# Turning attention probabilities by DMA instead of on TensorE, with the order of the work rearranged around it

### What does this kernel compute?

```python
def ada_rms(x, t, w, tw):
    n = x * rsqrt(mean(square(x), axis=-1, keepdims=True) + EPS)
    return n * (w * (1.0 + t @ tw.T))[:, None, :]

h = ada_rms(x, time_emb, ln1_w, ln1_tw)
q, k, v = h @ Wq.T, h @ Wk.T, h @ Wv.T          # 8, 1 and 1 heads of 32
q, k = apply_rope(q, pos_ids), apply_rope(k, pos_ids)
attn = softmax(q @ k.T / sqrt(32), axis=-1)
x = x + (attn @ v) @ Wo.T
h = ada_rms(x, time_emb, ln2_w, ln2_tw)
return x + (silu(h @ Wg.T) * (h @ Wu.T)) @ Wd.T
```

### Which lines change?

The exponentials stay in SBUF, where ScalarE writes their 16-bit high part and GpSimd (VectorE before) the low part; both go into the storage of the adaptive-norm weights, which are no longer needed. SyncE issues DMA transposes, four for a sequence (two halves of four heads, high and low), into `pT_hi` and `pT_lo`. TensorE's iteration begins with the context. The inputs of sequences 4 to 15 come in two loads right behind the weights, in place of twelve issued in step with their landing. The pieces of the MLP and the work of the other engines are put in another order. The stores share SyncE's program with the transposes.

```diff
-SPARE = dict(before_qk=18, before_scores=3, between_halves=6, after_probs=4, after_context=1, ...)
-PIECES = (((0, 0, 0, 0, 2, 1, 2, 4), (0, 2, 1, 1, 1, 1, 1, 4)), ((1, 1, 1, 1, 0, 2, 2, 5), (0, 2, 1, 1, 1, 1, 1, 4)),
-          ((1, 1, 1, 1, 0, 2, 2, 5), (0, 2, 3, 0, 2, 0, 5, 0)))
+SPARE = dict(before_qk=18, before_scores=3, after_context=1, after_qk=1, after_turn=1, after_out=3)
+PIECES = (((0, 0, 0, 2, 0, 7), (2, 0, 0, 2, 1, 6)), ((1, 1, 0, 2, 0, 9), (2, 0, 0, 2, 1, 6)), ((1, 1, 0, 2, 0, 9), (2, 3, 0, 2, 0, 5)))
...
+        p_parts = tw_sb[:].rearrange("p n c h -> p (n c h)").bitcast(F16).rearrange("p (l h t) -> p l h t", l=2, t=S)
+        p_hi, p_lo = p_parts[:, 0], p_parts[:, 1]
...
-            with sp.Fori(2, G) as g:
-                sp.wait_ge(ld_xT, 16 * g)
-                sp.wait_ge(ld_x, 16 * g)
-                load_group(g)
+            rest = slice(4, B)
+            sp.dma_start(xT_sb[:, rest], xT[:, rest]).then_inc(ld_rest, 16)
+            sp.dma_start(x_sb[:, rest], x[:, rest]).then_inc(ld_rest, 16)
+
+            def turn_probs(t):
+                for i in range(2):
+                    half = slice(HH * i, HH * i + HH)
+                    wait(sp, ctx_mm, 2 * (t - 1) + i + 1)
+                    wait(sp, p_hi_done, 2 * t + i + 1)
+                    sp.dma_start_transpose(pT_hi[:, half], p_hi[:, half].rearrange("p h t -> p (h t)")).then_inc(p_turned[i], 16)
+                    wait(sp, p_lo_done, 2 * t + i + 1)
+                    sp.dma_start_transpose(pT_lo[:, half], p_lo[:, half].rearrange("p h t -> p (h t)")).then_inc(p_turned[i], 16)
...
# GpSimd
+            def p_low(t, i):
+                half = slice(HH * i, HH * i + HH)
+                wait(pool, p_hi_done, 2 * t + i + 1)
+                wait(pool, p_turned[i], 32 * t)
+                nc.gpsimd.tensor_tensor(p_lo[:, half], probs[:, half], p_hi[:, half], ALU.subtract).then_inc(p_lo_done, 1)
...
                     if mid:
                         split_v(t + 1)
+                        p_low(t + 1, 0)
+                        p_low(t + 1, 1)
...
# ScalarE
             def p_high(t, i):
-                wait(act, p_turned, 2 * t + i + 1)
-                wait(act, ctx_mm, 2 * (t - 1) + i + 1)
-                nc.scalar.activation(pT_hi[:, HH * i:HH * i + HH], (bank_b, bank_a)[i][:].rearrange("p (h t) -> p h t", t=S),
-                                     ACT.Copy).then_inc(p_hi_done, 1)
+                half = slice(HH * i, HH * i + HH)
+                wait(act, exp_done, 2 * t + i + 1)
+                wait(act, p_turned[i], 32 * t)
+                nc.scalar.activation(p_hi[:, half], probs[:, half], ACT.Copy).then_inc(p_hi_done, 1)
...
                     if mid:
-                        exps(t + 1, 0)
+                        for i in range(2):
+                            exps(t + 1, i)
+                            p_high(t + 1, i)
                     if not (m is None and s == 1):
                         square2(t, s)
+                    if more:
+                        qkv_out(t + 2, s)
...
# TensorE
             def context(t):
                 wait(pe, v_done, t + 1)
                 for i in range(2):
-                    wait(pe, p_lo_done, 2 * t + i + 1)
+                    wait(pe, p_turned[i], 32 * (t + 1))
...
-                    turn_probs(t, not mid, spare)
-                    if spare:
-                        keep_warm(SPARE["after_probs"])
+                    context(t)
                     mlp(next(n))
-                    if s == 0 and tail is not None:
-                        turn_x2(t - 1, 1, NPAIR * (tail + 1))
-                    mlp(next(n))
-                    if s == 1 and m is not None:
+                    if s == 0 and m is not None:
+                        turn_x2(t - 1, 1, None if tail is None else NPAIR * (tail + 1))
+                    elif m is not None:
                         turn_x2(t - 1, 0, NPAIR * m + 2)
-                    context(t)
...
-                    mlp(next(n))
                     if mid:
                         turn_qk(t + 1)
...
# VectorE
-                    p_low(t, 0)
-                    p_low(t, 1)
```

More of the change, by code:

```diff
@@ L61 @@
 TAIL = 4
-SPARE = dict(before_qk=18, before_scores=3, between_halves=6, after_probs=4, after_context=1, after_qk=1, after_turn=1, after_out=3)
-PIECES = (((0, 0, 0, 0, 2, 1, 2, 4), (0, 2, 1, 1, 1, 1, 1, 4)), ((1, 1, 1, 1, 0, 2, 2, 5), (0, 2, 1, 1, 1, 1, 1, 4)),
-          ((1, 1, 1, 1, 0, 2, 2, 5), (0, 2, 3, 0, 2, 0, 5, 0)))
+SPARE = dict(before_qk=18, before_scores=3, after_context=1, after_qk=1, after_turn=1, after_out=3)
+PIECES = (((0, 0, 0, 2, 0, 7), (2, 0, 0, 2, 1, 6)), ((1, 1, 0, 2, 0, 9), (2, 0, 0, 2, 1, 6)), ((1, 1, 0, 2, 0, 9), (2, 3, 0, 2, 0, 5)))
 ROUND = 1.5 * 2.0**23
@@ L137, in layer_kernel @@
             sem(n) for n in ("ld_xT", "ld_x", "ld_cond", "ld_tw2", "ld_wqkv", "ld_rope", "ld_ident"))
+        ld_rest = sem("ld_rest")
         ld_wo, ld_wgu, ld_wd, stored = sem("ld_wo"), sem("ld_wgu"), sem("ld_wd"), sem("stored")
@@ L150, in layer_kernel @@
         k_turned, q_turned, k_ready, q_ready = (sem(n) for n in ("k_turned", "q_turned", "k_ready", "q_ready"))
-        scores_mm, max_done, shift_done, exp_done, p_turned, p_hi_done, p_lo_done = (
-            sem(n) for n in ("scores_mm", "max_done", "shift_done", "exp_done", "p_turned", "p_hi_done", "p_lo_done"))
+        scores_mm, max_done, shift_done, exp_done, p_hi_done, p_lo_done = (
+            sem(n) for n in ("scores_mm", "max_done", "shift_done", "exp_done", "p_hi_done", "p_lo_done"))
+        p_turned = [sem("p_turned0"), sem("p_turned1")]
         ctx_mm, ctx_summed, rden_done, ctx_done = (sem(n) for n in ("ctx_mm", "ctx_summed", "rden_done", "ctx_done"))
@@ L220, in _, with store_group @@
             sp.dma_start(wd_sb[:], wd).then_inc(ld_wd, 16)
-            with sp.Fori(2, G) as g:
-                sp.wait_ge(ld_xT, 16 * g)
-                sp.wait_ge(ld_x, 16 * g)
-                load_group(g)
-            with sp.Fori(0, G - 1) as g:
-                wait(sp, y_done, 2 * g + 2)
-                sp.dma_start(out[:, bass.ds(2 * g, 2)], x_sb[:, bass.ds(2 * g, 2)]).then_inc(stored, 16)
+            rest = slice(4, B)
[9 more added lines that the diff above has]
+                    sp.dma_start_transpose(pT_lo[:, half], p_lo[:, half].rearrange("p h t -> p (h t)")).then_inc(p_turned[i], 16)
+            def store_group(m):
+                wait(sp, y_done, 2 * m + 2)
+                sp.dma_start(out[:, bass.ds(2 * m, 2)], x_sb[:, bass.ds(2 * m, 2)]).then_inc(stored, 16)
+            for t in range(4):
+                turn_probs(t)
+            for g in range(2, G):
+                turn_probs(2 * g)
+                store_group(g - 2)
+                turn_probs(2 * g + 1)
+            store_group(G - 2)
             for t in (B - 2, B - 1):
@@ L300, in part @@
                     t = 2 * g + s
+                    mid = more or s == 0
                     if catches_up(s, m, tail):
                         rstd2_of(t - 1, 1)
-                    if more or s == 0:
+                    if mid:
                         qk_low(t + 1)
@@ L310, in part @@
                         rstd1_of(t + 2, s)
-                    if more or s == 0:
+                    if mid:
                         split_v(t + 1)
+                        p_low(t + 1, 0)
+                        p_low(t + 1, 1)
                     if m is None:
                         weight_low(W_POOL[2 * s + 1])
+                    if not (m is None and s == 1):
+                        rstd2_of(t, s)
                     if m is not None and s == 1:
                         low_of_pair(m, 2)
[L317 to L320, removed]
                     if more:
                         rope_sum(t + 2)
-                    if m is not None and s == 1:
-                        low_of_pair(m, 3)
+                    if m is not None:
+                        low_of_pair(m, 3 * s)
             pool.wait_ge(consts_set, 3)
@@ L332, in _ @@
             rope_sum(1)
+            p_low(0, 0)
+            p_low(0, 1)
             schedule(pool, part)
@@ L344, in square1 @@
             def square1(t, s, loaded):
-                wait(act, ld_x, 16 * loaded)
+                if isinstance(loaded, int):
+                    act.wait_ge(*((ld_x, 16 * loaded) if loaded <= 2 else (ld_rest, 32)))
                 wait(act, sq1_done, t)
@@ L352, in norm1_high @@
             def norm1_high(t, s, loaded):
-                wait(act, ld_xT, 16 * loaded)
+                if isinstance(loaded, int):
+                    act.wait_ge(*((ld_xT, 16 * loaded) if loaded <= 2 else (ld_rest, 32)))
                 wait(act, ada_done, 1)
@@ L389, in exps @@
                 wait(act, shift_done, 2 * t + i + 1)
-                wait(act, p_turned, 2 * (t - 1) + i + 1)
+                wait(act, p_lo_done, 2 * (t - 1) + i + 1)
                 for h in range(HH * i, HH * i + HH):
@@ L448, in part @@
                     mid = more or s == 0
```

(56 more changed lines are left out.)

### What does the profiler show before the change?

The page is one execution under the profiler, slowest core; times in us unless marked ns, Lnnn a source line. Parts: engine busy times, 40 slices in busy tenths (PEclk is TensorE's granted clock), DMA queues, the critical chain, the costliest instruction groups (busy, mean ns, idle before and its releaser), DMA issues.

```text
span 269.4 us, 6691 instructions
## 1 busy us (share of the span) xinstructions
PE 244.7 (91%) x2097; PEld 236.0 (88%) x2097; DVE 200.8 (75%) x473; ACT 171.9 (64%) x484; POOL 119.8 (44%) x219
## 2 busy tenths in 40 slices
PE   2667587789999999999999999999999999999996
PEld 2656476689999999999999999999999999989995
DVE  3568989967978598868976798679786988495253
ACT  2478677667795677668675767676957775643230
POOL 1161948425653464626471657246534644314050
PEclk9999989999999999999999999999999999999999
DMA  6892432000001000100001000100010001000101
GB/s 199 274 390 96 112 127 78 4 0 2 1 1 41 2 0 1 39 0 0 0 0 39 0 0 0 39 0 0 0 39 0 0 2 40 2 0 0 41 0 41
DMA packets 5200, 10.86 MB, mean 40 GB/s; under 512 B 1088, under 2 KB 1472, under 8 KB 4928
## 3 DMA queue, kind: packets, MB, share of 16 engines
q1 hardware_dynamic: 4464, 10.05, 10.6%
q10 hardware_dynamic: 720, 0.61, 0.7%
HBM read 8.55 MB, written 2.10 MB: 40 GB/s over the span
## 4 chain that ended last, share of the span: by engine, by line
PE 73%; DVE 13%; issue 6%; ACT 3%; DMA 2%; SPq 1%; POOL 1%; DVEq 1%; ACTq 0%
PE mlp_ps L533 15%; PE mlp_ps L535 15%; PE mlp_ps L534 15%; PE half_ps L573 6%; PE half_ps L598 3%; DVE ctx_sum L794 3%; DMA tw_sb<-in_tw_dram 2%; DVE ctx_n L802 2%; PE bank_a L588 2%; PE bank_b L588 2%; PE bank_a L607 2%; PE bank_a L533 2%; PE bank_a L535 1%; PE bank_a L534 1%; PE bank_b L533 1%
## 5 line engine op out<-in xcount | busy, mean ns | idle before, releaser
L533 PE MATMUL mlp_ps<-h_hi,wgu_hi 128*128 (+1 forms) x256 | 74.4, 291 | 0.1
L535 PE MATMUL mlp_ps<-h_hi,wgu_lo 128*128 (+1 forms) x256 | 72.0, 281 | 0.0
L534 PE MATMUL mlp_ps<-h_lo,wgu_hi 128*128 (+1 forms) x256 | 71.9, 281 | 0.0
L285 POOL TENSOR_TENSOR m_lo<-wgu_sb,m_hi 128x512 fp32r<-128x512 f32 x31 | 40.0, 1290 | 48.2 <-ACT m_hi L437 48.2
L392 ACT ACTIVATE probs<-half_ps,shift 128x128 f32<-128x128 f32 x128 | 36.5, 379 | 23.6 <-DVE shift L780 23.6
L533 PEld LDWEIGHTS mlp_ps<-h_hi,wgu_hi 128*128 128x128 f32 x256 | 48.3, 189 | 0.4 <-DVE h_lo L823 0.3
L534 PEld LDWEIGHTS mlp_ps<-h_lo,wgu_hi 128*128 128x128 f32 x256 | 48.4, 189 | 0.0
L535 PEld LDWEIGHTS mlp_ps<-h_hi,wgu_lo 128*128 128x128 f32 x256 | 48.3, 189 | 0.0
L847 DVE SCALAR_TENSOR_TENSOR wgu_sb<-wgu_sb,mlp_ps 128x512 f32<-128x512 f32 x32 | 22.0, 688 | 31.4 <-ACT wgu_sb L432 31.4
L533 PE MATMUL mlp_ps<-wd_hi,m_hi 128*128 128x256 f32 x128 | 38.0, 297 | 0.0
L535 PE MATMUL mlp_ps<-wd_hi,m_lo 128*128 128x256 f32 x128 | 35.9, 280 | 0.0
(11 more groups left out here) (107 smaller groups left out, 613.9 us busy)
## 6 DMA issues: line engine op xcount, KB each, us to landing
xT_sb<-in_xT_dram SPq DMA_DIRECT2D x8, 256.0 KB, 3.0
x_sb<-in_x_dram SPq DMA_DIRECT2D x8, 256.0 KB, 3.5
wgu_sb<-in_wgu_dram SPq DMA_DIRECT2D x1, 2048.0 KB, 10.2
out_dram<-x_sb SPq DMA_DIRECT2D x7, 256.0 KB, 2.0
wd_sb<-in_wd_dram SPq DMA_DIRECT2D x1, 1024.0 KB, 12.3
tw_sb<-in_tw_dram SPq DMA_DIRECT2D x2, 256.0 KB, 4.8
wqkv_sb<-in_wqkv_dram ACTq DMA_DIRECT2D x1, 320.0 KB, 6.6
wo_sb<-in_wo_dram ACTq DMA_DIRECT2D x1, 256.0 KB, 7.1
```

The source lines that it names most:

```text
L285: nc.gpsimd.tensor_tensor(m_lo[:, 2 * q:2 * q + 2], act_m[:, q % 2], m_hi[:, 2 * q:2 * q + 2].bitcast(F32), ALU.subtract).then_inc(m_lo_do ...
L533: nc.tensor.matmul(out_ap, a_hi, b_hi, start=first, stop=False)
L534: nc.tensor.matmul(out_ap, a_hi, b_lo, start=False, stop=False)
L535: return nc.tensor.matmul(out_ap, a_lo, b_hi, start=False, stop=last)
```

### What were the times without the change?

| what | before |
|---|---|
| timed runs, us | 272.4 (272.3 to 272.75) |
| span of the profiled execution, us (its own time is not listed apart from the timed runs) | 269.4 |
| busy, us: TensorE, VectorE, ScalarE, GpSimd | 244.7, 200.8, 171.9, 119.8 |
| chain that ended last, by engine | PE 73%, DVE 13%, issue 6%, ACT 3%, DMA 2% |
| DMA rate in the first four of 40 slices, GB/s | 199, 274, 390, 96 |
| scores of even and odd sequences start in the chain of waits, us | 128.39, 141.00, 156.91, 169.52 |
| copy of probabilities' high part on ScalarE, mean us, one half (4 heads) | 0.60 |
| their low part on VectorE, mean us, one half | 0.68 |

### What did the forecast say?

TensorE was taken to set the pace (busy 29.60 of 30 us). 272.4 us, less 13.4 for transposes removed, plus 11 for the start and 7 for stalls, gave 277 us, 8 in 10 between 263 and 293 us.

### What happened to the run time?

The edit cost 12.2% of the run time.

| what | before | after |
|---|---|---|
| timed runs, median, us | 272.35 (271.64 to 272.75) | 305.69 (304.54 to 306.24) |
| ratio of the times | | 1.122 (95% interval 1.118 to 1.126) |
| span of the profiled execution, us | 269.4 | 302.7 |
| mean granted TensorE clock, 1 being 2.4 GHz | 0.994 | 0.943 |
| busy, us: TensorE, VectorE, ScalarE, GpSimd | 244.7, 200.8, 171.9, 119.8 | 238.0, 176.4, 173.5, 160.4 |

The kernel became slower by 33.3 us. First the page of the kernel after: busy times, busy tenths and clock in 40 slices, the chain that ended last, and groups.

The account below looks back on a forecast made before the run.

Parts of the forecast that it names:

- TensorE's transposes would be worth 13.4 us: On TensorE: removing 128 transposes of probabilities saves about 13.4 us, some 0.84 us a sequence, where TensorE never waits for their replacement.
- A DMA transpose would land in 2 to 3 us, the last half near 11 us after scores: Between scores and context: 128 KB turned by DMA takes 2 to 3 us; scores issue from 128.11 us, last half lands near 139.
- Stalls would cost 7 us in all, mostly ahead of context: TensorE after the start: context due near 137 us, before its transposes land; 1 to 2 us in most pairs, 7 us summed.
- the delayed QKV copy: In the sequence pairs: a later QKV copy adds some unsized stall, eating the 1.7 us a pair saved.
- The start would lose 11 us: First three sequences, without MLP cover: some 2 to 3 us each, plus perhaps 4 us of transposes queued behind later loads.
- The way to the other side, the last pieces cover the transposes: Strongest case for faster: transposes land within 2 us, last MLP pieces cover them, start loses 6 us; about 265 us; faster 0.38.

### Why was the prediction wrong?

The direction was forecast (slower, at 277 us), the size was not: 305.69 us lies above the range of 263 to 293 us. Two kernels between the one before and the one after split the 33.3 us of the loss:

- With the probabilities split in SBUF and no turning at all, in the old order of work, the kernel took 284.25 us: 11.9 us more than before, though TensorE no longer makes its 128 transposes. The later inputs come in two loads there as well, whose share was not tested apart.
- With the new order and the low part on GpSimd, still without any turning, it took 297.35 us: 13.1 us more.
- With the DMA transposes, which is the change, it took 305.69 us: 8.3 us more.

So 25.0 of the 33.3 us are there before a single DMA transpose is made, and the main cause is the longer way from scores to context through a split in SBUF, with the order of work that was made to cover it. Without that order the transposes are dear: in the old one they alone cost 57.3 us (284.25 us without them, 341.55 us with them), some 20 us of it in matmuls at a lower clock.

- **TensorE's transposes would be worth 13.4 us.** Four issue in 0.42 us, so the work taken off was of that size. It never showed as time. TensorE's busy time fell by only 6.7 us (244.7 to 238.0), though 158 matmuls were gone, the 128 transposes and 30 without use in the start. The mean granted clock fell from 0.994 to 0.943, with slices of the start at 5 tenths, the 1.2 GHz level, after waits of up to 9.3 us; the prediction had no term for that. Even the old order with no turning whatever is 12 us slower than the kernel before: once the exponentials, both copies and the subtraction stand in line ahead of context, TensorE waits for that way (1.30 us ahead of one context of a pair).
- **A DMA transpose would land in 2 to 3 us, the last half near 11 us after scores.** This was right: 2.4 to 2.5 us from issue to landing, and the last one landed 10.8 us after scores began (157.8 and 147.02 us). By that reading alone a stall ahead of context would be expected; there was none in that pair, since TensorE reached context later, held up 1.46 us by another wait just before.
- **Stalls would cost 7 us in all, mostly ahead of context.** This is the step that failed. It priced one wait, that for the transposes, at 1 to 2 us in most pairs, and put "some more" for the delayed QKV copy. In the steady part TensorE waited 5.34 us in a pair of sequences, none of it ahead of context: 2.05 us for ScalarE's copy of the turned k, 1.46 us for an MLP low part, 0.77 us for the low part of k, 0.53 us twice ahead of scores. The pair took 31.5 us in place of 28.5, and against the 26.8 us that the saving alone would have given that is 4.7 us, over the six to seven pairs behind the start some 30 us and not 7. Without the transposes a pair took the same time (31.7 against 31.8 us in the mean of four), so in the steady part the new order costs all of that and the DMA nothing more.
- **The start would lose 11 us.** The size was near. Scores of sequence 3 began 10.1 us later than before (67.04 and 56.99 us), although the transposes of three sequences, 2.5 us, were saved by then: some 12.6 us. Its parts were partly luck. Three contexts waited 25.3 us in all, and the first of them, until 31.58 us, did not wait for a transpose held up by the later loads. The first transpose of a high part did land late, 4.1 us after its issue at 24.04 us, just behind the last load, but the low part was later still: GpSimd worked on it from 27.88 us only, behind the rotary sum. That sum stands behind a QKV copy, which had itself been moved behind the two copies of the high part (25.61 us in place of 23.90 us). Between sequences 3 and 6 the kernel fell back 5.9 us more, so the loss did not end with the start.
- **The way to the other side, the last pieces cover the transposes.** They did cover them in the steady part. The prediction took that condition, with a smaller loss in the start, to be enough for 265 us. It was not: to cover them, the QKV copy went behind both halves of the probabilities in ScalarE's queue, and VectorE then waited 32.3 us for it in all, 0.5 us before; the turning of q and k came close behind context.

What in the new order costs those 13.1 us, and what keeps a pair at 31.7 us without transposes, is not settled. Four kinds of single repair were tried and each was as slow or slower: pieces put back between the turning of q and k and that of the context (16 us slower, with and without transposes), ScalarE's copies of the turned k and q moved ahead (7.0 us slower with transposes, 7.7 us without), the low part moved to VectorE (307.10 against 305.69 us), and GpSimd's low parts cut to almost nothing (301.19 against 297.35 us without transposes). Each time the wait that was aimed at shrank and others grew. So neither a lack of filler at one place nor GpSimd's load is the cause by itself. The late QKV copy is common to all of them. VectorE's idle time for it is not the cost by itself, as it fell to 3.2 us when the low part went to VectorE and the kernel was no faster; but to move the copy back between the halves in the new order was not tried, so its share stays open.

One limit of the old order's prices: in those two kernels the low parts were computed at the end of VectorE's iteration. Context, and the transposes of both halves, waited for them, and an earlier place might make both the 12 us and the 57 us smaller.

### What carries over to other kernels?

Work that is taken off the busiest engine is gained only if what replaces it is done in time; add up the whole new way, copy, subtraction, issue and landing, against the filler behind it, before counting the saving. When a long latency is hidden by moving filler and other engines' work, look at every engine's queue for what now stands behind what: the wait goes from the place you watched to several that you did not. A share of the chain that leaves the busiest engine (73% to 36% here) was a quick sign of it in this case.

### What did the runs show of the hardware?

A DMA transpose of 128 x 512 16-bit elements within SBUF holds SyncE 1.2 to 1.3 us and, in the median, lands 2.4 to 2.5 us after its issue began. Where the next one was only held up by the queue they follow 1.26 to 1.28 us apart (issues at 134.75, 136.03 and 137.29 us in the old order), so the issue sets that pace. The queue's packets show the transfer itself. In the new order with the transposes, then without them (packets, MB, share of 16 engines' span):

```profile
q1 hardware_dynamic: 37840, 18.44, 24.4%
```

```profile
q1 hardware_dynamic: 3024, 10.04, 8.9%
```

Of spans of 302.7 and 297.2 us these shares are 73.9 and 26.5 us, so the 64 transposes took 47.4 us of all 16 engines, an estimated 0.74 us each, near 180 GB/s. "Advanced Engine Details and Errata" of the Trainium skill, section X-Bar Transpose (TRN2), expects 350 to 400 GB/s; by that figure 128 KB would be an estimated 0.35 us of transfer. The trace shows about twice that, and most of the 2.4 us is still issue and latency.

A product on VectorE took longer when a wide GpSimd operation ran at the same time. In the timelines of the kernel before, two like products for the context took 0.48 us beside a GpSimd operation on one element a partition, and 1.56 us when they met a subtraction of 512 elements a partition that had begun just before:

```profile
139.17 0.48 DVE L802 TENSOR_TENSOR ctx_n<-ctx_sum,rden 128x128 f32<-128x128 f32 x2
...
154.14 1.56 DVE L802 TENSOR_TENSOR ctx_n<-ctx_sum,rden 128x128 f32<-128x128 f32 x2
```

```profile
139.00 0.55 POOL L247 TENSOR_TENSOR rstd<-var,minus_half 128x1 f32<-128x1 f32 x1
...
154.06 1.28 POOL L285 TENSOR_TENSOR m_lo<-wgu_sb,m_hi 128x512 fp32r<-128x512 f32 x1 [0.81 <-ACT m_hi L437]
```

Over the whole kernel one of the 32 products took 282 ns in the median and 1355 ns at most. The second pair ended at 155.70 us, after GpSimd's subtraction had ended at 155.34 us. "SBUF — State Buffer" of the Trainium skill, section SBUF: two separate sides, says that a VectorE operation with two SBUF inputs and a GpSimd operation that reads SBUF exclude one another for the whole instruction. For the wide subtraction the trace agrees, by the 1.1 us between the two durations; the GpSimd operation on one element a partition, which ran from 139.00 to 139.55 us, did not hold up the products that began at 139.17 us. The change put 37.6 us more of wide subtractions on GpSimd; what they cost VectorE there was not measured.
